# Feed-forward output of an adaLN block: squares taken from PSUM by ScalarE, gating and residual on VectorE

### Which function is being tuned?

```python
h = _layernorm(x) * (1 + cb) + sb
gate_up = einsum('bsh,oh->bso', h, w_gu)        # 512 -> 2 * 1408
gate, up = gate_up[..., :I], gate_up[..., I:]
y = einsum('bsi,hi->bsh', silu(gate) * up, w_down)   # 1408 -> 512
rms = sqrt(mean(y * y, axis=-1) + 1e-6)
x = x + gb * (y / rms)                          # gb: one row per batch
```

### What was edited?

ACT no longer copies `y[t]` to SBUF; it squares the sums where they are, in PSUM, and squares now come in step 1 (tiles 0 to 2) and step 2 (tile 3). DVE then multiplies `y[t]` from PSUM by the gates into `y_sb`, tiles 0 and 1 at the end of step 1, tile 2 after the g = 1 sums of step 2, tile 3 after its g = 2 sums; that operation is now the one that signals `y_read`. Later DVE scales by `rms` and adds the residual in one operation, where it formerly scaled and gated and POOL added. POOL keeps the store.

```diff
-        def take_y(n, t):
-
+        def squares(n, t):
             act.wait_ge(hid_used, (n * FC + FC - 1) * TT + t + 1)
-            nc.scalar.activation(y_sb[:, t, :], y[t][:], ACT.Copy, scale=FP4_SCALE).then_inc(y_read, 1)
-
-        def squares(n, t):
-            act.wait_ge(y_read, n * TT + t + 1)
-
+            wait(act, rms_steps, 12 * n)
             wait(act, squares_ready, n * TT + t)
             act.wait_ge(down_ready, FC)
-            nc.scalar.activation(down_full[:], y_sb[:, t, :], ACT.Square,
+            nc.scalar.activation(down_full[:], y[t][:], ACT.Square, scale=FP4_SCALE,
                                  accum_out=sum_sq[:, t:t + 1]).then_inc(squares_ready, 1)
...
-                if f == LAG and not first:
-                    take_y(n - 1, TT - 1)
...
+                if f == LAG and not first:
+                    squares(n - 1, TT - 1)
...
-                if not first:
-                    if f == LAG - 1:
-                        for t in range(TT - 1):
-                            take_y(n - 1, t)
-                    if SQUARE_AT <= f < SQUARE_AT + 2:
-                        for t in (2 * (f - SQUARE_AT), 2 * (f - SQUARE_AT) + 1):
-                            squares(n - 1, t)
+                if not first and f == LAG - 1:
+                    for t in range(TT - 1):
+                        squares(n - 1, t)
...
         def gate_y(n, t):
 
+            dve.wait_ge(squares_ready, n * TT + t + 1)
+            if t == 0:
+                dve.wait_ge(gb_loaded, 16 * (n + 1))
+                wait(dve, o_ready, n * TT)
+            nc.vector.scalar_tensor_tensor(y_sb[:, t, :], y[t][:], FP4_SCALE, gb_all[:],
+                                           ALU.mult, ALU.mult).then_inc(y_read, 1)
+
+        def finish_out(n, t):
+
             if t == 0:
                 dve.wait_ge(rms_steps, 12 * (n + 1))
-                dve.wait_ge(gb_loaded, 16 * (n + 1))
+                dve.wait_ge(res_loaded, 16 * (n + 1))
                 wait(dve, out_stored, 16 * n)
-            nc.vector.scalar_tensor_tensor(o_sb[:, t, :], y_sb[:, t, :], rms[:, t:t + 1], gb_all[:],
-                                           ALU.mult, ALU.mult).then_inc(y_gated, 1)
+            dve.wait_ge(y_read, n * TT + t + 1)
+            nc.vector.scalar_tensor_tensor(o_sb[:, t, :], y_sb[:, t, :], rms[:, t:t + 1], x_res[:, t, 0:D],
+                                           ALU.mult, ALU.add).then_inc(o_ready, 1)
...
                     if g == 1 and not (first and f == 0):
                         product(q - 1, 1 - s)
+                    if f == LAG and g < 3 and not first:
+                        gate_y(n - 1, g + 1)
...
+                if f == LAG - 1 and not first:
+                    for t in range(2):
+                        gate_y(n - 1, t)
                 if not first and 0 <= f - gate_at(last) < TT:
-                    gate_y(n - 1, f - gate_at(last))
+                    finish_out(n - 1, f - gate_at(last))
```

More of the change, by code:

```diff
@@ L1442, in mlp @@
         sem("hid_hi_ready"), sem("hid_ready"), sem("hid_used"))
-    squares_ready, y_read, y_gated, o_ready = (
-        sem("squares_ready"), sem("y_read"), sem("y_gated"), sem("o_ready"))
+    squares_ready, y_read, o_ready = sem("squares_ready"), sem("y_read"), sem("o_ready")
     shifted, rms_steps = sem("shifted"), sem("rms_steps")
@@ L1467, in mlp @@
     TURN_AT = 4
-    SQUARE_AT, ROOT_AT, GATE_AT = LAG, LAG + 2, LAG + 5
+    ROOT_AT, GATE_AT = LAG + 2, LAG + 5
     def gate_at(last):
@@ L1586, in expand_low @@
                                     ALU.subtract).then_inc(down_ready, 1)
[L1588 to L1594, removed]
         def store(n):
@@ L1618, in emit @@
                     expand_low(f + 2)
[L1619 to L1622, removed]
+                if f - gate_at(last) == TT - 1 and not first:
+                    store(n - 1)
         def finish():
@@ L1749, in finish @@
             act.wait_ge(squares_ready, NB * TT)
+            act.wait_ge(o_ready, (NB - 1) * TT)
             nc.scalar.activation(y_sb[:, TT - 1, :], y[TT - 1][:], ACT.Copy, scale=FP4_SCALE).then_inc(y_read, 1)
@@ L1878, in finish @@
                                     ALU.subtract).then_inc(last_hid, 1)
-            dve.wait_ge(y_gated, (NB - 1) * TT)
+            dve.wait_ge(o_ready, (NB - 1) * TT)
             dve.wait_ge(squares_ready, (NB - 1) * TT)
```

### What did one profiled run look like?

How to read it: one execution, slowest core, us unless ns; L and a number is a source line. 1 busy time by engine, 2 the same in 40 slices (tenths; PEclk the granted TensorE clock), 3 DMA queues, 4 the chain that set the end, 5 groups by cost and what they waited for, 6 DMA issues and landing times. The chain is left out here.

```text
span 1069.8 us, 16682 instructions
## 1 busy us (share of the span) xinstructions
PE 1033.8 (97%) x5668; PEld 802.1 (75%) x5668; DVE 835.6 (78%) x1547; ACT 520.6 (49%) x884; POOL 230.8 (22%) x194
## 2 busy tenths in 40 slices
PE   3998999999999999999999999999999999999996
PEld 2766777877787877557787887887877878878884
DVE  4655887888788858769977878878888788788787
ACT  4544462625352535456555464464464554653533
POOL 0000201300220012325511321312312313213223
PEclk9999999999999999999999999999999999999998
DMA  9514302412231314344301030030210210200202
GB/s 344 226 50 139 128 21 80 149 45 102 98 102 55 103 61 158 110 161 169 119 1 40 1 103 28 3 127 1 65 65 1 89 40 1 89 1 1 89 1 79
DMA packets 29609, 86.80 MB, mean 81 GB/s; under 512 B 5204, under 2 KB 6612, under 8 KB 24152
## 3 DMA queue, kind: packets, MB, share of 16 engines
q1 hardware_dynamic: 26264, 70.38, 19.6%
q10 hardware_dynamic: 2256, 8.09, 1.9%
q0 software_dynamic: 1008, 7.34, 1.6%
HBM read 63.17 MB, written 22.63 MB: 80 GB/s over the span
## 5 line engine op out<-in xcount | busy, mean ns | idle before, releaser
L1853 DVE SCALAR_TENSOR_TENSOR acc<-bank,scale,acc 128x512 f32<-128x512 f32 x528 | 369.5, 744 | 99.7 <-PE bank L114 97.9
L114 PE MATMUL bank<-h_hi,gu_w 128*128 128x512 f32 x704 | 284.1, 403 | 2.7 <-DVE acc L1853 1.0
L114 PE MATMUL bank<-h_lo,gu_w 128*128 128x512 f32 x704 | 276.8, 393 | 0.0
L114 PE MATMUL bank<-down_w,hid_hi 128*128 128x512 f32 x704 | 217.6, 390 | 0.2
L1615 POOL TENSOR_TENSOR hid_lo<-gate,hid_hi 128x512 fp32r<-128x512 f32 x87 | 112.7, 1295 | 397.3 <-ACT hid_hi L1687 397.3
L1716 ACT ACTIVATE acc<-bank,scale 128x512 f32<-128x512 f32 x176 | 120.5, 685 | 126.0 <-PE bank L114 125.9
L114 PEld LDWEIGHTS bank<-h_hi,gu_w 128*128 128x128 f32 x704 | 131.9, 187 | 46.6 <-ACT h_full L1663 12.6
L114 PEld LDWEIGHTS bank<-down_w,hid_hi 128*128 128x128 f32 x704 | 131.6, 188 | 31.5 <-issue 2.1
L114 PEld LDWEIGHTS bank<-h_lo,gu_w 128*128 128x128 f32 x704 | 132.2, 188 | 29.5 <-issue 0.2
L114 PE MATMUL bank<-down_w,hid_lo 128*128 128x512 f32 x352 | 139.2, 395 | 0.0
L1687 ACT ACTIVATE hid_hi<-gate 128x512 fp32r<-128x512 f32 x87 | 55.0, 632 | 151.3 <-DVE gate L1836 149.1
(11 more groups left out here) (193 smaller groups left out, 1603.8 us busy)
## 6 DMA issues: line engine op xcount, KB each, us to landing
x_in<-x_after_attention SPq DMA_DIRECT2D x8, 1028.0 KB, 4.8
x_in<-in_x SPq DMA_DIRECT2D x8, 1024.0 KB, 5.3
x_res<-x_after_attention SPq DMA_DIRECT2D x7, 1028.0 KB, 6.2
x<-in_x SPq DMA_DIRECT2D x7, 1024.0 KB, 5.5
out<-o_sb POOLq DMA_DIRECT2D x7, 1024.0 KB, 8.8
words<-in_gu_down_words SPq DMA_DIRECT2D x22, 256.0 KB, 2.6
gate_up_values<-words SPq DMA_DIRECT2D x22, 256.0 KB, 2.0
gu_w<-gate_up_values SPq DMA_DIRECT2D x11, 512.0 KB, 8.1
```

Source lines behind the costliest of these rows:

```text
L114: last = nc.tensor.matmul(out, stationary, moving, start=start_first and i == 0, stop=stop_last and i == len(parts) - 1)
L1853: nc.vector.scalar_tensor_tensor(acc[s][u][:], part[(2 * g + u) % 4][:], scale[:, u, f, g:g + 1], acc[s][u][:], ALU.mult, ALU.add).then_in ...
```

### How fast was the old version?

| what | value |
|---|---|
| time, median of 3 | 1072.74 us (1072.18 to 1072.82) |
| profiled execution, own time | 1071.47 us |
| its span | 1069.8 us |
| PE busy | 1033.8 us (97%) |
| DVE busy | 835.6 us (78%) |
| ACT busy | 520.6 us (49%) |
| POOL busy | 230.8 us (22%) |
| feed-forward stretch 560 to 630 us: PE, DVE, ACT, POOL busy | 69.96, 57.31, 35.43, 18.27 us |
| chain of waits, share of span: PE, DVE | 32%, 1% |

### What happened to the run time?

The kernel now needs 0.93% more time.

The changed kernel took 1082.89 us, the median of 4 runs (1081.76 to 1084.0), beside 1072.77 us before: 1.0093 times as long, 95% interval 1.0078 to 1.0108, so 10.1 us slower. In a later measurement it took 1083.67 us beside 1071.94 us, ratio 1.0109 (1.0091 to 1.0127), so 11.7 us slower.

A forecast was written before the change was run, and what follows sets the result against it. PE was taken to set the time (busy 69.96 of 70 us); late starts of 0.4, 1.0 and 0.3 us plus three signals of 0.1 us made about 2 us per boundary, 14 us over 7, so 1087 us, range 1081 to 1092.

The forecast's parts named there:

- PE bounds this stretch: Where the change acts, PE is busy 69.96 of 70 us; a microsecond standing still at a block boundary is never made up.
- work taken from ACT (14 us) and POOL (33 us) saves nothing: ACT, DVE and POOL have idle time there; 28 copies of 595 ns leaving ACT and adds leaving POOL save nothing.
- tiles 0, 2 and 3 would be late and tile 1 not: PE's down matmuls in step 2: tile 0 some 0.4 us late, tile 2 1.0, tile 3 0.3; tile 1 in time.
- The sum, 2 us for a boundary and 14 us in all: Late starts of tiles 0, 2, 3 plus some 0.1 us per signal: about 2 us at each of 7 boundaries, 14 us.
- the queue on DVE: Bank-freeing gatings, four of 680 ns, queue behind DVE's sums (1.42 us for g = 1) and product (0.68), delaying PE.
- The 0.1 us for each of three signals: At each block boundary, some 0.1 us added for each of three signals, within the boundary's about 2 us.
- the later operation on DVE (scaling with the residual) only takes another's place: On DVE, the later operation only takes the place of one that was there; no saving claimed.
- The forecast's other way: PE's waits vanish in slack between DVE's idle 1.81 us and the signals; time stays at 1072.5 us; chance of same 0.04.

### Why was the prediction right, and where its sum was too large?

The main cause of the loss: the operation that frees the four `y` banks for the next block was a copy on ACT and became a gating on DVE, which stands there behind the sums of the gate/up products, so PE starts the down matmuls of tiles 0, 2 and 3 late at each of the 7 boundaries. Shown by this: with the same operations on DVE, but tiles 0 and 2 (and with them 3) gated before the sums that had stood ahead of them, the kernel took 1072.26 us beside 1071.63 us before, no difference; with an ACT copy as the sender again, the squares and the gating reading that copy, and DVE's gatings where the change had put them, 1073.77 us. The changed kernel took 1082.89 us beside 1072.77 us.

Point by point:

- That PE bounds this stretch (69.96 of 70 us busy) and never makes up a pause: right. The late starts add up to 11.3 us in the trace, and the feed-forward part grew by 11.4 us.
- That work taken from ACT (14 us) and POOL (33 us) saves nothing: right; neither engine was on PE's path.
- That tiles 0, 2 and 3 would be late and tile 1 not: right, in that order of size, 0.30, 0.88 and 0.18 us in a middle boundary where 0.4, 1.0 and 0.3 were forecast.
- The sum, 2 us for a boundary and 14 us in all, was too large; 1.5 to 1.7 us and 11.3 us were seen in the trace, and 10.1 us in the time (11.7 in the later measurement), at the low end of the range. The term that was mis-sized is the queue on DVE: the three late starts came to 1.36 us in a middle boundary where 1.7 was forecast. Durations were added up, 0.68 us for a gating and for the product, while the next operation on DVE starts 0.60 us after such a one (two gatings together took 1.28 us; the product began at 708.07 and the gating behind it at 708.67). The chain of sums, product and gating is so 0.08 or 0.09 us shorter at each link. Some of it is rounding: a gating that ends at 700.7 where PE starts at 700.37 is 0.33 us late, not 0.4. The 0.1 us for each of three signals came out in size (0.11), but by luck, since it isn't the signal: from the end of the gating to PE's start passed 0.06 us, which the late starts contain, and each stop cost some 0.11 us more at the next matmul.
- That the later operation on DVE (scaling with the residual) only takes another's place: right. With the residual add on POOL again, and the gate row loaded in time, the time was 1083.54 us beside 1083.67 us.
- One condition was not looked at: the gating now needs the gate row 5 or 6 steps earlier than before. That it cost nothing was luck of the forecast: the row came in time because DVE, and no longer POOL, finishes the last tile. With the add put back on POOL and nothing else the row was late, DVE stood for it 4.09 us at one boundary, and the kernel took 1108.58 us. So moving the residual add to DVE, which saves nothing by itself, is what kept the early gating from costing 25 us more; loading the row earlier does the same, as the 1083.54 us above show.
- The forecast's other way, pauses that vanish in DVE's idle 1.81 us of each step, did not come: that idle time lies before the sums of g = 1, while the gatings of tiles 0 and 2 come due behind a run of sums.

VectorE works strictly in order here: in the changed kernel the gating of tile 2 began at 708.67, behind the sums and the product, though its bank had been complete and squared since 704.6. The Trainium skill, page "TensorE: Matmul & The Clock Gate", in the table at its head, states this of the queues, those of ScalarE, VectorE and GpSimd as strict FIFO; the trace agrees.

### What carries over to other kernels?

Where TensorE is never idle, as here, the price of a change is the date of the signal that lets it go on, not the work of the other engines: look which operation frees a PSUM bank, what stands before it in its engine's program order, and when TensorE wants the bank. Here two ways cost next to nothing: the copy on ScalarE frees the bank, or the freeing operation on VectorE is put ahead of the run of sums. If an operation moves earlier, look also at its other inputs, and at what starts their loads.

### What did the runs show of the hardware?

- A stop of TensorE costs a little more than its length: after each late start the next matmul came 0.56 to 0.58 us after the start of its pair instead of 0.45 or 0.46, some 0.11 us more, in all 21 cases of one trace. The Trainium skill, page "TensorE: Matmul & The Clock Gate", section "Single matmul latency", gives a matmul by itself at the full clock 398 cycles over its columns; by this page an estimate of 0.17 us at 2.4 GHz. The measured 0.11 us is less, and no run here shows what it is made of.
- Stops of 0.2 to 0.9 us left the granted clock at 1.00. After one of 4.5 us (2.68 us of work in 7 us) it was 0.82 on average over the next 8 us: 0.53 from 712 to 715 us, nearly all of it at the lower of the two levels of 1.2 and 2.4 GHz, with the matmuls 0.43 us apart, and 1.00 from 715 to 720 us.
- DVE's scaling of one tile, with two inputs in SBUF, took 744 ns in the changed kernel, where POOL did nothing beside it. In the kernel before, POOL's add of the tile before fell beside 21 of the 28, which took 1090 to 1380 ns; the other 7 took 740 to 750 ns. The Trainium skill, page "GPSIMD Engine Reference", section "1. Specifications", names contention with a VectorE instruction that has two SBUF inputs; the runs agree. The gatings show the other side. With one input in PSUM they took 690 ns even where POOL was at work beside them for 0.6 us or more (tile 0, in the kernel with tiles 0 and 2 gated earlier). Tile 3's gating, with POOL beside it for its first 0.2 to 0.3 us, took 680 to 690 ns from PSUM in the changed kernel, and 750 to 840 ns from SBUF in the kernel where an ACT copy frees the banks.
- The load of the gate row took 3.3 us ahead of the load of `x_res`, 5.0 us behind 1 MB of `x_res`, and 8.2 us behind it and beside the store of 1 MB (medians of 7).
